# Top-p graph kernel: choices and weights of the first step five tiles ahead, ScalarE in the first search, other places for the addends

**Profiler page.** One profiled execution on the slowest core, in us unless ns is written; L12 is line 12 of the kernel. 1 busy time (PEld: TensorE's weight loads), 2 busy tenths in 40 slices (PEclk: granted clock), 3 DMA queues, 4 the chain that ended last, 5 costly groups with the idle time before them and its releaser, 6 DMA issues.

```text
span 934.3 us, 10274 instructions
## 1 busy us (share of the span) xinstructions
PE 808.7 (87%) x3647; PEld 645.3 (69%) x3647; DVE 632.5 (68%) x1270; ACT 347.2 (37%) x516; POOL 120.1 (13%) x156
## 2 busy tenths in 40 slices
PE   2756899999888888978988799887898789999997
PEld 1644778887667767856766577666676667877885
DVE  7466999974748777328877666989889777860000
ACT  4654323323121211235786665024555543330000
POOL 2400100000000000000000000002565620002350
PEclk9985899999999998989999899898988999999999
DMA  8911556463420110347444667310113457836772
GB/s 289 307 51 46 213 199 250 170 240 119 153 74 30 46 46 24 104 133 260 160 172 171 209 234 249 126 53 23 47 58 116 153 163 246 298 113 240 261 262 100
DMA packets 72998, 145.00 MB, mean 155 GB/s; under 512 B 6458, under 2 KB 42526, under 8 KB 67680
## 3 DMA queue, kind: packets, MB, share of 16 engines
q1 hardware_dynamic: 72928, 144.18, 44.7%
HBM read 98.04 MB, written 46.13 MB: 154 GB/s over the span
## 4 chain that ended last, share of the span: by engine, by line
PE 46%; DVE 33%; ACT 8%; DMA 5%; issue 5%; DVEq 1%; SPq 0%; POOL 0%; ACTq 0%; POOLq 0%
PE ACC L1997 29%; PE ACC L2015 7%; DVE cand L1569 5%; DVE X L1579 5%; ACT X L1096 5%; DMA part_d<-STG 3%; DVE X L1597 3%; DVE E L1649 2%; PE ACC L1915 2%; PE BIG L1969 2%; PE BIG L1932 2%; PE BIG L1981 2%; DVE PAN L1373 2%; DVE state L1356 1%; DMA STG<-part_d 1%
## 5 line engine op out<-in xcount | busy, mean ns | idle before, releaser
L1997 PE MATMUL ACC<-XA,PAN 128*128 128x512 f32 (+3 forms) x1452 | 352.4, 402 | 17.7 <-DVE STG L1433 5.8
L1997 PEld LDWEIGHTS ACC<-XA,PAN 128*128 128x128 f32 (+3 forms) x1452 | 271.7, 189 | 84.9 <-issue 14.6
L1444 DVE SCALAR_TENSOR_TENSOR X<-E,state 128x1354 bf16<-128x1354 f32 (+1 forms) x69 | 109.4, 1632 | 0.1
L1096 ACT ACTIVATE X<-E,state 128x1354 bf16<-128x1354 f32 (+1 forms) x60 | 84.7, 1415 | 20.1 <-DVE state L1540 20.1
L1997 PE MATMUL ACC<-XB,PAN 128*128 128x512 f32 (+3 forms) x363 | 82.7, 390 | 0.0
L1997 PEld LDWEIGHTS ACC<-XB,PAN 128*128 128x128 f32 (+3 forms) x363 | 66.7, 184 | 15.8
L1010 ACT CAST PAN<-BIG 128x1408 fp32r<-128x1408 f32 x33 | 43.9, 1330 | 70.7 <-PE BIG L1981 70.7
L2202 PE MATMUL ACC<-XB,PAN 128*128 128x512 f32 (+3 forms) x242 | 68.2, 446 | 0.0
L798 POOL TENSOR_TENSOR STG<-STG,AR 128x512 f32<-128x512 f32 x8 | 10.8, 1344 | 413.8 <-DMA STG<-in_x_dram 411.5
L2202 PEld LDWEIGHTS ACC<-XB,PAN 128*128 128x128 f32 (+3 forms) x242 | 52.4, 217 | 13.6
L1024 ACT ACTIVATE STG<-ACC,state 128x512 f32<-128x512 f32 (+1 forms) x22 | 15.1, 688 | 112.4 <-PE ACC L1997 60.3
(11 more groups left out here) (265 smaller groups left out, 1111.8 us busy)
## 6 DMA issues: line engine op xcount, KB each, us to landing
PAN<-panels_d SPq DMA_DIRECT2D x22, 1408.0 KB, 6.3
panels_d<-PAN SPq DMA_DIRECT2D x11, 1408.0 KB, 5.6
E<-panels_d SPq DMA_DIRECT2D x8, 1408.0 KB
AR<-in_adj_dram SPq DMA_DIRECT2D x10, 677.0 KB, 5.9
E<-in_adj_dram SPq DMA_DIRECT2D x10, 640.0 KB
ht_d<-XB SPq DMA_DIRECT2D x22, 256.0 KB, 3.7
XB<-ht_d SPq DMA_DIRECT2D x11, 512.0 KB, 4.5
xat_d<-XB SPq DMA_DIRECT2D x11, 512.0 KB, 3.5
```

What stands on the lines that cost most here:

```text
L1096: last = nc.scalar.activation(X[0:R, N + 8:2 * N + 8].bitcast(BF16)[:, o:o + N], Et(i), f, bias=minus_try[0:R, i:i + 1], accum_out=out_[0: ...
L1444: nc.vector.scalar_tensor_tensor(out=scratch(len(evaluated))[0:R, :], in0=Et(i), scalar=t_try[0:R, i:i + 1], in1=Et(i), op0=ALU.is_gt, op1 ...
L1997: last = nc.tensor.matmul(acc[0:R, :], pan(slot, ph)[0:c, k * P:k * P + R], nat(rhs, rh, k), start=(m == 0), stop=(m == n - 1))
```

**Timings so far.**

| what | value |
|---|---|
| time, median of 3 | 936.86 us (934.95 to 937.27) |
| profiled execution | 936.05 us, span 934.3 us |
| busy share of the span | PE 87%, DVE 68%, ACT 37% |
| one comparison on VectorE, L1444 | 69 of them, mean 1632 ns |
| one comparison pass on ScalarE, L1096 (two make a tile) | 60 of them, mean 1415 ns |
| starts of L2015, tiles 0, 1, 2, 7, 8, 9 of the first loop | 118.46, 133.33, 148.23, 221.76, 241.85, 255.66 us |
| starts of L1997, tiles 0 to 10 of the second loop | 271.69, 286.03, 296.73, 313.85, 323.36, 338.94, 349.73, 367.63, 377.12, 389.79, 398.87 us |
| end of ScalarE's round 3 of the second search, L1111 | 528.22 us |

**Task.**

```python
h = relu(layernorm(x))                       # x: 1354 x 512, adj: 1354 x 1354
R = (adj + I) / rowsum(adj + I)
Xf = Xa = h; Z = 0
for s in range(2):
    logits = (Xa @ W1) @ W2 @ (Xa @ W3).T
    A = softmax of the largest logits of each row that hold 0.9 of its softmax mass
    Xf = R @ Xf
    Xa = A @ Xa
    Z += Xf @ U1[s] + Xa @ U2[s]
x = x + layernorm(h + Z) * gamma + beta
h = relu(layernorm(x))
x = x + 1e-8 * (D adj_sym D) @ h             # D: inverse roots of the degrees
```

**Change tried.** In the first search ScalarE evaluates three of the 11 tiles in each of the three rounds (a Relu and a Sign pass each), and VectorE eight; the service steps stand after other comparisons. The first six choices and first five weights of step 1 are made inside the first loop, and the second loop chooses six and weighs five tiles ahead. In step 2 the addends are loaded into the third and fourth place of STG, the first two of them while the sums of the part before are still being stored.

```diff
-ACT_TILES = 5
+ACT_TILES = (3, 5)
...
+        AHEAD = 5
...
+                if i == 4:
+                    load_part(0)
+                    load_part(1)
...
-                if i < 2:
-
-                    sp.wait_ge(part_stored[i % 2], 16 * total(i % 2))
-                sp.dma_start(stg(i % 2, i), part_d[span(i), :]).then_inc(part_loaded[i % 2], 16)
+                sp.dma_start(stg(2 + i % 2, i), part_d[span(i), :]).then_inc(part_loaded[i % 2], 16)
...
+            def first_search(r, k, summed):
+
+                if k == 0:
+                    act.wait_ge(try_made, r + 1)
+                act.wait_ge(row_summed, summed)
+                act_evaluate(0, NT - ACT_TILES[0] + k)
+                if k == ACT_TILES[0] - 1:
+                    act_round_done()
...
+                if i == 0:
+                    first_search(0, 0, 2)
+                    first_search(0, 1, 2)
+                if i in (2, 3):
+                    first_search(i - 1, 0, i + 2)
                 if i >= 1:
                     t_high_part(NT + i - 1)
+                if i in (2, 3):
+                    first_search(i - 1, 1, i + 2)
                 act.wait_ge(rR_made, i + 1)
                 product_out(i, rR)
+                if i in (0, 2, 3):
+                    first_search((0, 0, 1, 2)[i], 2, i + 2)
...
-            PER_STEP = 5
+            STEPS = (3, 7, 13, 17, 22)
...
-            rg1_step(7)
             choose(0, 0)
-            rg1_step(8)
-            choose(0, 1)
-            rg1_step(9)
-            weigh(0, 0)
-            choose(0, 2)
-            rg1_step(10)
-            weigh(0, 1)
+            rg1_step(len(STEPS))
+            for i in range(AHEAD):
+                rg1_step(len(STEPS) + 1 + i)
+                weigh(0, i)
+                choose(0, i + 1)
...
-                if i + 2 < NT:
-                    weigh(0, i + 2)
+                if i + AHEAD < NT:
+                    weigh(0, i + AHEAD)
...
-                if i + 3 < NT:
-                    choose(0, i + 3)
+                if i + AHEAD + 1 < NT:
+                    choose(0, i + AHEAD + 1)
...
-                    if i == NT - 2:
-                        join_flags(0)
+                    if i >= NT - AHEAD:
+                        join_flags(i - (NT - AHEAD))
...
-                if i + 3 < NT:
-                    join_flags(i + 3)
+                if i + AHEAD + 1 < NT:
+                    join_flags(i + AHEAD + 1)
```

More of the change, by code:

```diff
@@ L148, in gnn_kernel @@
         half_dinv = t_try
-        minus_try, sign_sum = colsum, nmax
+        minus_try, sign_sum = (rD, colsum), nmax
         reach = m_lo
@@ L250, in ar, with xs @@
             return AR[0:rows(i), (i % 2) * N:(i % 2 + 1) * N]
-        def xs(i, pad=False):
-            o = (i % 2) * (N + 8)
+        def xs(i, pad=False, s=1):
+            o = (i % 2 if s else 0) * (N + 8)
             return X[0:rows(i), o:o + N + (8 if pad else 0)]
@@ L261, in gnn_kernel @@
         RT = 3
+        ROUNDS_OF_0 = 1 + len(AIMS[0])
+        AHEAD = 5
         def row2(i):
@@ L285, in flag_sum @@
         def flag_sum(m):
-            if m < NT:
-                b = (NT + m) % 2
+            if m < AHEAD:
+                b = (NT - AHEAD + m) % 2
+            elif m < NT:
+                b = (NT + m + AHEAD) % 2
             else:
@@ L618, in load_panel, with load_part @@
                 sp.dma_start(PAN[:, (i % 2) * 2 * NW:(i % 2 + 1) * 2 * NW].bitcast(F32), panels_d[i]).then_inc(panel_loaded[i % 2], 16)
+            def load_part(i):
+                if i >= 2:
+                    sp.wait_ge(part2_stored[i % 2], 16 * uses(i - 2))
+                sp.wait_ge(part_stored[i % 2], 16 * uses(i))
+                sp.dma_start(stg(2 + i % 2, i), part_d[span(i), :]).then_inc(part_loaded[i % 2], 16)
             for i in range(NT):
+                if i == 4:
+                    load_part(0)
+                    load_part(1)
                 if i == NT - 3:
@@ L641, in _ @@
                              v.partition_broadcast(P)).then_inc(gb_loaded, 16)
[L644 to L647, removed]
-                if i < 2:
-                    sp.wait_ge(part_stored[i % 2], 16 * total(i % 2))
-                sp.dma_start(stg(i % 2, i), part_d[span(i), :]).then_inc(part_loaded[i % 2], 16)
-            load_part(0)
-            load_part(1)
             for i in range(NT):
@@ L658, in _ @@
                 sp.wait_ge(part2_made, i + 1)
-                sp.dma_start(part2_d[span(i), :], stg(i % 2, i)).then_inc(part2_stored[i % 2], 16)
+                sp.dma_start(part2_d[span(i), :], stg(2 + i % 2, i)).then_inc(part2_stored[i % 2], 16)
                 if i + 2 < NT:
@@ L665, in load_part2 @@
                 if i < 2:
+                    sp.wait_ge(part_stored[i % 2], 16 * total(i % 2))
                     sp.wait_ge(part2_stored[i % 2], 16 * total(i % 2))
@@ L961, in _, with act_evaluate, act_round_done @@
                 batch_high_part(b)
+            scratched = [0]
+            def act_evaluate(s, i):
+                R = rows(i)
+                for f, out_ in ((ACT.Relu, m_try), (ACT.Sign, sign_sum)):
+                    scratched[0] += 1
+                    if scratched[0] > 2:
+                        act.wait_ge(act_scratched, scratched[0] - 2)
+                    o = (scratched[0] % 2) * N
+                    last = nc.scalar.activation(X[0:R, N + 8:2 * N + 8].bitcast(BF16)[:, o:o + N], Et(i), f,
+                                                bias=minus_try[s][0:R, i:i + 1], accum_out=out_[0:R, i:i + 1])
+                    last.then_inc(act_scratched, 1)
+            def act_round_done():
+                act.wait_ge(act_scratched, scratched[0])
+                nc.scalar.copy(act_scratch, act_scratch).then_inc(act_evaluated, 1)
+            def first_search(r, k, summed):
[5 more added lines that the diff above has]
+                    act_round_done()
             def exps(s, i):
@@ L996, in row_sum @@
                     act.wait_ge(row_summed, i)
+                if scratched[0]:
+                    act.wait_ge(act_scratched, scratched[0])
                 nc.scalar.activation(X[0:R, N + 8:2 * N + 8], ar(i), ACT.Copy,
@@ L1087, in _ @@
             spread_roots(1)
[L1089 to L1101, removed]
+            share = NT - ACT_TILES[1]
             for r in range(1 + len(AIMS[1])):
-                act.wait_ge(try_made, r + 1)
-                for k in range(ACT_TILES):
+                act.wait_ge(try_made, ROUNDS_OF_0 + r + 1)
+                for k in range(ACT_TILES[1]):
                     for i, n in V_AFTER.items():
@@ L1107, in _ @@
                             v_high_part(i)
-                    act_evaluate(NT - ACT_TILES + k)
-                act.wait_ge(act_scratched, scratched[0])
-                nc.scalar.copy(act_scratch, act_scratch).then_inc(act_evaluated, 1)
+                    act_evaluate(1, NT - ACT_TILES[1] + k)
+                act_round_done()
             dumps = [0]
@@ L1432, in rg2_step @@
                 R = rows(i)
-                nc.vector.scalar_tensor_tensor(out=stg(i % 2, i), in0=ACC[(i + 1) % 2][0:R, :], scalar=rR[0:R, i:i + 1],
-                                               in1=stg(i % 2, i), op0=ALU.mult, op1=ALU.add).then_inc(part2_made, 1)
+                nc.vector.scalar_tensor_tensor(out=stg(2 + i % 2, i), in0=ACC[(i + 1) % 2][0:R, :], scalar=rR[0:R, i:i + 1],
+                                               in1=stg(2 + i % 2, i), op0=ALU.mult, op1=ALU.add).then_inc(part2_made, 1)
             def evaluate(i):
@@ L1519, in search0, with narrowing @@
                 guess(0)
+                narrowing(0, 0, between)
+            def narrowing(s, first, between):
+                share = NT - ACT_TILES[s]
                 n = 0
-                for r in range(1 + len(AIMS[0])):
+                for r in range(1 + len(AIMS[s])):
                     if r:
-                        interpolate_log(tries[0], AIMS[0][r - 1])
-                    link(nc.vector.tensor_copy(t_try.bitcast(I32), tries[0]))
-                    for i in range(NT):
+                        interpolate_log(tries[s], AIMS[s][r - 1])
+                    link(nc.vector.tensor_copy(t_try.bitcast(I32), tries[s]))
+                    nc.vector.tensor_scalar(minus_try[s], t_try, -1.0, None, ALU.mult).then_inc(try_made, 1)
+                    for i in range(share):
                         evaluate(i)
@@ L1528, in search0 @@
                         n += 1
[L1529 to L1548, removed]
+                    dve.wait_ge(act_evaluated, first + r + 1)
+                    a = slice(share, NT)
                     link(nc.vector.scalar_tensor_tensor(out=sign_sum[:, a], in0=sign_sum[:, a], scalar=float(N),
@@ L1552, in search1 @@
                                                         in1=m_try[:, a], op0=ALU.mult, op1=ALU.add))
-                    narrow_log(tries[1])
+                    narrow_log(tries[s])
                 link(nc.vector.tensor_copy(hi.bitcast(I32), hi))
```

(57 more changed lines are left out.)

**After the run.** New time over old: 0.9936, so faster.

The changed kernel takes 930.32 us against 935.99 us (medians of 7 each): ratio 0.9936, 95% interval 0.9914 to 0.9959. It is about 6 us faster; the forecast was 11.

| stretch | before | changed | changed, a second trace |
|---|---|---|---|
| start to first turn of a panel of adj | 91.66 | 93.45 | 91.97 |
| to the first product of the second loop | 180.03 | 183.67 | 182.40 |
| to the first logits of step 2 | 145.31 | 138.49 | 137.24 |
| to the first choice of step 2 | 162.16 | 156.68 | 157.53 |
| to the end of the span | 355.14 | 355.41 | 359.36 |

What follows compares the result with a forecast made beforehand. First loop bound by TensorE (about 14.7 us a tile) except where VectorE serves it late; second by VectorE while it chooses, then TensorE. Sum: 936.9 + 6 - 6 - 6 - 5 = 926 us, range 919 to 934.

Steps and rivals of the forecast that it cites:

- Step 2: Round 3 of step 2's search: the 7.72 us wait for the first addend goes, about 5 us won.
- Second loop: Tiles 5 to 10 of the second loop: 59.9 us become about 54 without waits for choices, 6 us won.
- Start of the first loop: First loop's start: service steps behind more comparisons delay the first U1 product about 3 us, then another 3; about 6 lost.
- End of the first loop: Tiles 7 to 8 of the first loop: fewer comparisons and spread choices bring back 5.4 us and perhaps 1 more.
- Perhaps 1 more: End of the first loop: perhaps 1 us won back beyond the 5.4 us between tiles 7 and 8.
- the first loop nets nothing: Whole first loop: about 6 us lost at its start are offset by what comes back at its end.
- The rival named in the forecast: First loop: ScalarE's 18 passes delay copies, VectorE's work spills over, 20 us lost, 946 us; slower overall given 0.10.

**Why the prediction was right on the direction and half wrong on the size.**

The kernel is about 6 us faster because two waits went: that for the first addend of step 2 (its stretch 5.5 us shorter in the first of two traces of the changed kernel) and those for choices in the second loop (6.8 us shorter). It is not 11 us faster, as forecast, because the first loop became 3.6 us longer (2.4 in a second trace) where it was to net nothing: its start lost 6.3 us, as forecast, but its end gave back only 2.7 to 4.0 of the forecast 6.4.

- **Step 2, forecast 5 us won: right.** The addends' early load into free places takes away the 7.7 us wait for the first of them; in the first trace the round then ends with ScalarE, as forecast. With this part alone the stretch from the first logits of step 2 to the first choice fell from 162.16 to 156.40 us and the kernel took 932.71 us against 936.44. With it undone in the changed kernel the wait was back (7.78 us) and the stretch took 163.24 us.
- **Second loop, forecast 6 us won: right.** VectorE sets the loop's pace only while it still chooses. The loop's tiles 5 to 10 took 59.93 us before and 52.80 us after, by the lead of five: with the lead set back to two and ScalarE's share kept, they took 59.31 us. To the first logits of step 2 the win is 6.8 to 8.1 us.
- **Start of the first loop, forecast 6 us lost: right in size and place, with half of the reason.** The forecast put the loss down to service steps that stand behind more comparisons than before: 3 us by the first U1 product and another 3 behind it. Measured from the first turn of a panel, 3.0 us were lost by the first product, 6.2 by the third and 6.3 by the fifth. But the places are not all of it: with the steps moved back to their old places, 3.9 us were back by the third product and TensorE waited for VectorE two tiles further on instead (93.6 us to the fifth product against 92.21, 3.2 of them slower matmuls behind the waits). The other half is VectorE's work ahead of the fifth product: 24 comparisons, three ends of a round, a first choice and five service steps, an estimated 79 us from their distances in the trace (1.55, 3.85, 5.9 and 4.9 us each) under the 73.7 us that five tiles of TensorE take; the same count gives about 71 us for the kernel before (26 comparisons, two ends of 3.1 us, no choice). With six service steps in the same search instead of five, so that the first choice falls behind the sixth, and ScalarE's passes a tile later, the products followed every 14.7 us again and the fifth came after 87.64 us.
- **End of the first loop, forecast 6.4 us back: the step that failed.** The 5.4 us between tiles 7 and 8 did come back (14.55 us apart instead of 20.09), though not for the reason given. The forecast blamed three choices for a low half that came 3.67 us late there, and counted on VectorE's lighter search. The trace of the kernel before shows VectorE idle for 9.41 us ahead of the choice behind which that low half stood, until ScalarE had summed the last rows into a place that the two shared; the change gives the choices another place and drops that wait. (With the lead set back to two and the rest of the change kept, the two tiles are 14.57 us apart as well; the new place was not tried alone.) "Perhaps 1 more" did not come, and part was lost again: tiles 5 to 7, with a matmul for a flag ahead of their turn, are 15.0 us apart instead of 14.7, which costs 0.8 us; the last turn waits 2.07 us for VectorE where it waited 1.40; and in the first trace the twelve matmuls behind it took 4.24 us where 2.98 stood before, at a granted clock of 0.67 instead of 1.00 in the second trace, where they take 2.98 us again. Of 6.4 us, 2.7 came back in the first trace and 4.0 in the second (90.19 us against 94.15). So "the first loop nets nothing" became a loss of 2.4 to 3.6 us.
- **What else the sum lacked.** The first trace of the change is 1.8 us late before it reaches changed code (0.3 in the second), and its second loop took 69.07 us for tiles 0 to 5 (67.25 before, 67.79 in the second trace). Most of these differences lie between executions of one kernel and belong to the range, not to the sum.

The rival named in the forecast, ScalarE's 18 passes delaying its copies so that the first loop loses 20 us, did not come at that size. In the changed kernel the long waits of TensorE in the first loop are ended by VectorE, which comes to them straight from its own work. Where the search is spread over six tiles the passes do show a little: ahead of the first U1 product VectorE waits 2.08 and 0.87 us for a row sum and a copy that ScalarE makes behind two passes, and TensorE then waits 1.55 us for VectorE (0.77 before the change). That is about 0.8 of the 1.8 us that still lack there by the fifth product; it is read from the trace and was not tried alone.

**What to carry to other kernels.**

When work moves under a loop of another engine, add up the mover's work ahead of each point at which the other engine waits for it, not over the whole loop: here VectorE had lost nine comparisons (about 14 us) to ScalarE and still had too much to do ahead of the fifth product. Five service steps at other places in that work only moved the waits; a sixth step in it took most of them away. When an engine is late, look first at whether it was busy or idle: the low half at the end of the first loop was late because VectorE itself had waited 9.41 us for a shared place, and not because its search was long. And a transfer that waits only because its buffer is still being stored from is worth a look of its own: two free places were worth as much here as the rest of the change (alone they took the kernel from 936.44 to 932.71 us, and the change without them to 932.50).

**What the runs showed of the hardware.**

Unchanged code at the start moved by up to 3.5 us between traces: the first turn of a panel came at 89.95 to 93.45 us in the eight traces. One cause shows in the rows: the second group of 24 matmuls of the first projection took 5.72 us in five of the traces and 7.34, 8.00 and 8.03 in three. In the changed kernel's first trace it was 8.03, at a granted clock of 0.69 over these matmuls, where the kernel before had 1.00: part of them ran at 1.2 GHz instead of 2.4. It is not the only cause: the trace with 7.34 us reached the turn at 91.05, ahead of four of those with 5.72. The Trainium skill, page "TensorE: Matmul & The Clock Gate", section "Part 1: The HAM clock gate", says that the number of matmuls at the lower clock varies between runs of one kernel; the traces here agree, with 8.03 and 5.72 us for the same 24 matmuls in two executions of the changed kernel.
